# Value products of the rotary phases in two halves, batch 1's q behind the first maxima, a lag of 30 slots

**Profiler page.** The page is one execution under the profiler, slowest core; times in us unless marked ns, Lnnn a source line. Parts: engine busy times, 40 slices in busy tenths (PEclk is TensorE's granted clock), DMA queues, the critical chain, the costliest instruction groups (busy, mean ns, idle before and its releaser), DMA issues.

```text
span 317.0 us, 4583 instructions; the slowest of 8 cores (313.3 to 317.1 us)
## 1 busy us (share of the span) xinstructions
PE 273.5 (86%) x1448; PEld 84.2 (27%) x1448; DVE 240.3 (76%) x389; ACT 200.8 (63%) x425; POOL 129.7 (41%) x247
## 2 busy tenths in 40 slices
PE   6958658999998999989998999997888789998894
PEld 2422123222222232232223332232223133222212
DVE  3654957778798779848977899887999588986562
ACT  1152126678778768866765767875765276878871
POOL 4998530021100105231353148564766304545620
PEclk9986958799999999999999999999999799999999
DMA  5165006251561330520011200000000000000100
GB/s 142 51 170 159 21 1 169 65 168 33 220 152 53 98 109 1 126 77 2 0 44 60 91 19 2 1 2 3 0 4 0 1 3 2 1 2 0 37 0 33
DMA packets 12719, 16.80 MB, mean 53 GB/s; under 512 B 2156, under 2 KB 9004, under 8 KB 12556
## 3 DMA queue, kind: packets, MB, share of 16 engines
q1 hardware_dynamic: 12696, 16.52, 18.3%
HBM read 9.40 MB, written 6.82 MB: 51 GB/s over the span
## 4 chain that ended last, share of the span: by engine, by line
PE 55%; POOL 15%; DVE 12%; ACT 8%; issue 8%; DMA 1%; POOLq 0%; DVEq 0%; ACTq 0%
PE o_ps L580 14%; PE score_ps L550 12%; PE shift_ps L562 6%; DVE negmax L890 6%; ACT weights L737 5%; PE side_ps L667 5%; PE side_ps L674 5%; PE side_ps L613 3%; PE side_ps L594 2%; PE side_ps L655 2%; POOL roped L1196 2%; DVE weights L949 2%; POOL xn L1127 2%; POOL hidden L1184 2%; PE side_ps L641 1%
## 5 line engine op out<-in xcount | busy, mean ns | idle before, releaser
L890 DVE TENSOR_REDUCE negmax<-score_ps 128x1 f32<-128x512 f32 x256 | 164.0, 683 | 50.3 <-PE score_ps L550 49.4
L737 ACT ACTIVATE weights<-shift_ps 128x512 f32<-128x512 f32 x247 | 139.3, 600 | 65.4 <-PE shift_ps L562 63.9
L562 PE MATMUL shift_ps<-qt,kt 64*128 64x512 bf16 x247 | 85.9, 387 | 10.8 <-ACT weights L737 10.3
L550 PE MATMUL score_ps<-kt,qt 64*128 64x512 bf16 x256 | 85.5, 395 | 6.7 <-DVE negmax L890 5.4
L580 PE MATMUL o_ps<-weights,vt 128*32 128x512 f32 x512 | 69.2, 612 | 2.8 <-ACT o_sb L753 1.1
L949 DVE TENSOR_SCALAR weights<-weights 128x2048 f32<-128x2048 f32 x31 | 43.7, 1412 | 5.6 <-ACT weights L737 5.6
L550 PEld LDWEIGHTS score_ps<-kt,qt 64*128 64x128 bf16 x256 | 19.8, 95 | 98.4 <-DVE negmax L890 66.6
L1142 POOL CAST max_parts<-negmax 128x16 bf16<-128x16 f32 x16 | 4.0, 248 | 80.9 <-DVE negmax L890 80.8
L1196 POOL TENSOR_TENSOR roped<-roped 128x512 f32<-128x512 f32 (+2 forms) x24 | 23.0, 957 | 24.9 <-ACT roped L823 23.6
L562 PEld LDWEIGHTS shift_ps<-qt,kt 64*128 64x128 bf16 x247 | 18.9, 93 | 33.8 <-ACT weights L737 28.8
L823 ACT ACTIVATE roped<-side_ps,gate 128x128 f32<-128x128 f32 x64 | 18.3, 370 | 5.1 <-PE side_ps L674 5.1
(11 more groups left out here) (140 smaller groups left out, 281.0 us busy)
## 6 DMA issues: line engine op xcount, KB each, us to landing
kt<-k_dram SPq DMA_DIRECT2D x30, 96.0 KB, 2.5
qt<-q_dram SPq DMA_DIRECT2D x30, 96.0 KB, 2.5
w_ffn_sb<-in_w_ffn_dram SPq DMA_DIRECT2D x1, 1797.0 KB, 8.3
k_dram<-k_parts SPq DMA_DIRECT2D x8, 192.0 KB, 3.0
q_dram<-q_parts SPq DMA_DIRECT2D x8, 192.0 KB, 3.2
k_dram<-k_parts SPq DMA_DIRECT2D x8, 128.0 KB, 2.4
q_dram<-q_parts SPq DMA_DIRECT2D x8, 128.0 KB, 2.7
x_in<-in_x_dram SPq DMA_DIRECT2D x2, 256.0 KB, 4.7
```

Of the source, the lines that this page charges most:

```text
L550: pe.matmul(score_ps[:, u % SCORE_BANKS, :], qt[p % 2][row:row + ROWS, i // 2, 128 * tile:128 * tile + 128], kt[p % 2][row:row + ROWS, i / ...
L562: pe.matmul(to, kt[p % 2][row:row + ROWS, i // 2, 128 * tile:128 * tile + 128], qt[p % 2][row:row + ROWS, i // 2, :], start=True, stop=Tru ...
L737: act.activation(weights[:, QUAD * (quad % 2) + j, tile, :], shift_ring(u)[0], ACT.Exp, scale=SCALE).then_inc(weighed, 1)
L890: dve.tensor_reduce(negmax[:, n % 2, tile, i % 2, i // 2:i // 2 + 1], score_ps[:, u % SCORE_BANKS, :], AX.X, ALU.max, negate=True).then_in ...
```

**Starting point.**

| what | value |
|---|---|
| time, median of 3 runs (lowest to highest) | 320.98 us (320.38 to 321.59) |
| the profiled execution: its time; span of its slowest core | 319.12 us; 317.0 us |
| spans of the 8 cores | 313.3 to 317.1 us |
| mean granted TensorE clock of the 8 cores | 0.954 to 0.976 |
| PE, DVE, ACT, POOL busy | 273.5, 240.3, 200.8, 129.7 us |
| chain of work that ended last | PE 55%, POOL 15%, DVE 12%, ACT 8%, issue 8% |

**Task.**

```python
def layer(x):                                    # (16, 512, 128), 16 heads of 8
    xn = layernorm(x)
    return x + plain_attention(xn) + ffn_block(xn)

def plain_attention(x):
    q, k, v = split(x @ Wqkv.T)
    s = q @ k.T / sqrt(8)
    e = exp(clip(s - max(s), -50, 50))
    return (e / (sum(e) + 1e-6)) @ v @ Wout.T

def ffn_block(x):
    q, k, v = rope(x @ Wq), rope(x @ Wk_c @ Wk), x @ Wv_c @ Wv
    sa = softmax(q @ k.T / sqrt(8)) @ v @ Wo
    x = rmsnorm(x + sa)
    shared = swiglu(x @ W_shared_in) @ W_shared_out
    h = swiglu(x @ W1_shared)                    # 8 experts in 2 groups, the best 2 of the best group
    return rmsnorm(x + shared + sum_e(w[:, e] * (h @ W2_experts[e])))
```

**Patch.** Three things. Each value product of the two rotary phases is made in two instructions of 256 queries, the first two slots ahead of the second; the plain phases keep one of 512. In the tables the projections of batch 1 change places: `v0` and `v1` to slots 8 and 13, `q_rope` and `q_swap` to 22 and 24 (q's work on the other engines follows its table entries). The lag between score and shifted score goes from 27 to 30 slots, with all that is counted from it, and the transposes of the maxima move from the 19th to the 20th slot of their 16.

```diff
--- before.py
+++ after.py
@@ -62,7 +62,7 @@
 
 
 
-SHIFT_LAG = 27
+SHIFT_LAG = 30
 
 VALUE_LAG = 5
 
@@ -95,6 +95,14 @@
     return SHIFT_LAG + QUNITS * quad + QUAD * (tile + 1) + VALUE_LAG
 
 
+def value_steps(quad, tile):
+
+    at = value_slot(quad, tile)
+    if quad < B * QUADS:
+        return [(at - 2, quad, tile, slice(0, S // 2)), (at, quad, tile, slice(S // 2, S))]
+    return [(at, quad, tile, slice(0, S))]
+
+
 def heads_slot(p, gh):
 
     return value_slot(QUADS * p + 2 * gh + 1, NT - 1) + 1
@@ -108,10 +116,10 @@
 
     jobs = [(-20, "merge", 0), (-19, "xT", 0), (-18, "k_rope", 0), (-17, "k_swap", 0), (-16, "q_rope", 0),
             (-15, "q_swap", 0), (-14, "v0", 0), (-13, "v1", 0), (0, "xT", 1), (3, "k_rope", 1), (5, "k_swap", 1),
-            (8, "q_rope", 1), (10, "q_swap", 1), (22, "v0", 1), (25, "v1", 1)]
+            (8, "v0", 1), (13, "v1", 1), (22, "q_rope", 1), (24, "q_swap", 1)]
     for b in range(B):
         jobs += [(PLAIN_AT[b][0], "k_plain", b), (PLAIN_AT[b][1], "q_plain", b)]
-    jobs += [(QUNITS * n + 19, "max", n) for n in range(PHASES * QUADS)]
+    jobs += [(QUNITS * n + 20, "max", n) for n in range(PHASES * QUADS)]
     for k in range(OUTPUTS):
         p, half = min(k, PHASES - 1), k // PHASES
         jobs += [(heads_slot(p, gh) + OT_AFTER[p][gh] + half, f"oT{gh}", k) for gh in range(2)]
@@ -203,7 +211,7 @@
 
 
 def at_slot(table, slot):
-    return [(name, k) for at, name, k in table if at == slot]
+    return [entry[1:] for entry in table if entry[0] == slot]
 
 
 def need(eng, semaphore, value):
@@ -563,13 +571,13 @@
                           kt[p % 2][row:row + ROWS, i // 2, 128 * tile:128 * tile + 128],
                           qt[p % 2][row:row + ROWS, i // 2, :], start=True, stop=True).then_inc(shifted, 1)
 
-            def value(quad, tile):
+            def value(quad, tile, part):
                 p, gh, w = quad // QUADS, quad % QUADS // 2, quad % 2
                 if p < B:
                     pe.wait_ge(weighed, QUNITS * quad + QUAD * (tile + 1))
                 else:
                     pe.wait_ge(clipped, NT * (quad - B * QUADS) + tile + 1)
-                if tile == 0:
+                if tile == 0 and part.start == 0:
                     taken(pe, "v0", p % B)
                     taken(pe, "v1", p % B)
                     if w == 0:
@@ -577,11 +585,13 @@
                         need(pe, o_copied, copies(OUTPUTS - 1 if p + 1 == PHASES else p, 0) if gh else
                              copies(p - 1, 1) if p else 0)
                 for j in range(QUAD):
-                    mm = pe.matmul(o_ps[32 * j:32 * j + 32, :],
+                    mm = pe.matmul(o_ps[32 * j:32 * j + 32, part],
                                    vt[p][:, tile, QUAD * gh + j, 16 * w:16 * w + 32],
-                                   weights[:, QUAD * (quad % 2) + j, tile, :],
-                                   start=(w == 0 and tile == 0), stop=(w == 1 and tile == NT - 1))
-                mm.then_inc(valued, 1)
+                                   weights[:, QUAD * (quad % 2) + j, tile, part],
+                                   start=(w == 0 and tile == 0 and part.start == 0),
+                                   stop=(w == 1 and tile == NT - 1 and part.stop == S))
+                if part.stop == S:
+                    mm.then_inc(valued, 1)
 
             def side(name, k):
                 n = JOB_NUMBER[name, k]
@@ -700,7 +710,7 @@
             pe.wait_ge(rows_blank, 1)
             wake(WAKE_FIRST)
             second = [(at + EXPERTS_STEP, name, k) for at, name, k in JOBS if name[:3] == "exp"]
-            values = [(value_slot(quad, tile), quad, tile) for quad in range(PHASES * QUADS) for tile in range(NT)]
+            values = [step for quad in range(PHASES * QUADS) for tile in range(NT) for step in value_steps(quad, tile)]
             for slot in range(FIRST_SLOT, END_SLOT):
                 if 0 <= slot < ALL_UNITS:
                     score(slot)
@@ -712,8 +722,8 @@
                     partner(slot + 1)
                 if 0 <= slot - SHIFT_LAG < ALL_UNITS:
                     shift(slot - SHIFT_LAG)
-                for quad, tile in at_slot(values, slot):
-                    value(quad, tile)
+                for quad, tile, part in at_slot(values, slot):
+                    value(quad, tile, part)
                 for name, k in at_slot(second, slot):
                     experts_end(name, k)
                 for name, k in at_slot(JOBS, slot):
```

**After the run.** Slower: a run takes 7.1% more time than it did.

| what | before | after |
|---|---|---|
| time, median (lowest to highest) | 320.68 us (319.43 to 321.59) | 343.69 us (342.46 to 344.18) |
| ratio to before, 95% interval | | 1.0715 (1.0666 to 1.0763) |
| core 1, the slowest of both profiles: span | 317.1 us | 340.7 us |
| core 1: PE busy | 276.9 us | 299.6 us |
| core 1: DVE, ACT, POOL busy | 240.3, 200.9, 128.4 us | 241.6, 201.2, 127.4 us |

Only PE has clearly more to do, by 23 us. Lines of `before` 550, 562, 580, 737, 753, 890 are 558, 570, 588, 747, 763, 900 after the change.

What follows compares the result with a forecast made beforehand. In the rotary phases a short loop through three engines, not one engine, was taken as the bound. Savings of 5 (rotary phase 0), 1 (rotary phase 1) and 1 us (head) made 7 off 321: 314.0 us, range 309 to 319.5.

Steps and rivals of the forecast that it cites:

- Three more slots of lag cost nothing by themselves: Head and end: added slots are head slots filled by that time, and slots without a score at ScalarE's pace; 0 us.
- Value products in halves of 256 queries: Rotary phases: cutting the 1.06 us burst into two of about 0.55 us saves 5 us in phase 0, 1 in phase 1.
- the 5 that had been put: Rotary phase 0: 16 groups, each saving 0.3 us as four slots fall from 2.91 to 2.6 us; 5 us.
- What was forecast for rotary phase 1: Rotary phase 1: 16 x 0.08 = 1 us saved, with feed-forward matmuls also stalling the ring and PE nearly full.
- 0.1 had been put: Rotary phase 1: each split of a value product was taken to add about 0.1 us of PE work.
- q behind the first maxima: Head: the 3.35 us wait of the first maxima's transposes mostly goes; 1 us gained.
- q's chain: Head: batch 1's q work, some 5 us, expected to end just ahead of ScalarE's first exponential.
- The strongest way to a slower kernel: First shifted scores held 3 us by q's chain, plus 0.15 us PE per 32 doubled groups: 324 us; slower had chance 0.06.

**Why the prediction was wrong.**

The prediction was 314 us, 7 less than before; it came out 23 more, at 343.7 us, outside the range of 309 to 319.5. The main cause is the lag of 30 slots, a part of the change that was priced at nothing.

**"Three more slots of lag cost nothing by themselves": wrong, and the main cause.** With the lag at 30, the transposes of the maxima one slot later and nothing else changed, the kernel took 345.5 us against 320.2 (ratio 1.0796). What matters is that 30 is even. A score and a shifted score each fill 64 of the array's 128 rows, and the half is chosen by the parity of the unit. A slot s makes the score of unit s and the shifted score of unit s - lag. At 27 these lie on different halves and start together (264.28 and 264.28 us in the trace); at 30 they lie on the same half and run one behind the other (282.66 and 282.89). Each slot that stands alone between other matmuls then takes 0.53 in place of 0.32 us of PE, and PE of core 1 was busy for 299.6 in place of 276.9 us. In the changed kernel no two neighbouring matmuls on the same half started less than 0.22 us apart, 830 pairs on 8 cores, while 947 of 1770 pairs on different halves started within 0.02 us. Lags of 28 and 30 cost 5.5% and 8.0%, one of 31 costs 1.5%, and the whole change with 31 in place of 30 took 321.5 us in place of 343.7. The step that failed counted slots and the work in them and did not ask which rows a pair uses. The trace of the kernel before showed it: `score_ps` and `shift_ps` start in the same instant again and again, and both carry the shape 64*128. The changed kernel also had ACT wait more: 84.8 us for shifted scores in place of 63.7. Why a lag of 30 costs more than 28 is open; the difference stands mostly in rotary phase 0, 56.6 against 52.1 us on the mean of the cores.

**An odd lag is not free either.** Four more slots, from 27 to 31, cost 1.5%, 5 us. On the mean of the 8 cores 1.8 us of it stand ahead of the end of the first group of value products, 2.2 in rotary phase 0 (52.8 against 50.6), none in rotary phase 1 and 1.5 behind it. The end is a part of it: from the start of the last score to the end of the program core 1 took 34.9 us (319.6 - 284.7) in place of 31.0 (317.1 - 286.1), so that the end is longer by about one microsecond for each slot. The start of the program varies by itself: on that core the first score came 2.3 us earlier (21.1 against 23.4), which is not the work of the lag, and the first shifted score 1.5 us later (52.2 against 50.7). What makes rotary phase 0 longer was not traced. That the lag's length costs at all is a second miss of the same step, which had put it at nothing.

**Value products in halves of 256 queries, forecast 6 us: right in the loop, wrong in the sum.** The prediction had four slots of rotary phase 0 fall from 2.91 us to 2.6, 0.3 saved. The 2.91 was one good place and not the average, which was 3.17 us on core 1, but the saving held: with the halves alone the average was 2.90, the best places took 2.48, and the 16th group of value products ended 3.8 us earlier, against the 5 that had been put. At the end of the 17th, which closes the stage, 2.7 us were left. What was forecast for rotary phase 1, 1 us more, was a loss: on core 1, from the end of the 17th to the end of the 33rd group it was 67.9 us (174.70 - 106.80) in place of 65.9 (175.36 - 109.47). The kernel ended within the noise of before (ratio 0.9975, 0.9939 to 1.0012). Three things had been left out or set too low. The first half now stands two slots earlier and meets ScalarE's copy of the bank `o_ps`, for which PE waits 5.2 us in all in place of 1.1 on core 1; that the earlier start is what brings this wait is read from the trace and wasn't isolated. And a half is not half a burst: from its start to the next score it is 0.57 us (90.91 to 91.48, core 6), so that two are 1.14 against 1.00 (93.42 to 94.42), and there is one more change between shapes, where a score pair takes 0.30 to 0.32 us to the next value product but 0.22 to the next pair. Added up (an estimate), that is 0.24 us for each of 32 groups, where 0.1 had been put; PE's busy time does not show it, 60.4 us in rotary phase 1 at full clock against 60.2 before. And the clock fell. The three cores that kept the full clock in rotary phase 1 lost only 0.4 or 0.5 us there (66.3 or 66.4 against 65.9); each stretch of 3.4 us at half clock, of which three cores had one and two had two, cost 1 to 1.6 us more. So most of the 2.0 us that core 1 lost there is the clock. How the other two share in the rest, and in the gain of 1 us that did not come, wasn't isolated.

**q behind the first maxima, forecast 1 us: the mechanism right, the term too small.** Alone it took 317.9 us, 2.3 less than before (ratio 0.9944, 0.9919 to 0.9970). The wait of the first transposes fell from 3.35 to 0.39 us and the first exponential came 4.5 us earlier. The forecast let q's chain run until just ahead of the first exponential. With a lag of 30 that is what happened: ScalarE's first two roundings of q (48.03 and 49.92 us) stand ahead of the first exponential (50.46). With the lag left at 27 only the first rounding does, at 46.10, and the first exponentials follow it at 46.63.

**The strongest way to a slower kernel, as it had been put**, 324 us by q's late chain and by 0.15 us for each split group, named neither the cause nor the size.

**What to carry to other kernels.**

Where small matmuls share the array by rows, what is issued side by side is part of the kernel: write down which half each takes, and look whether a distance in a schedule (a lag, a ring, a prefetch) is bound to be odd. Read the pairs of equal start times in the trace before moving anything; they show an overlap that no busy share shows. And when a burst is cut and its first part moved ahead, ask which buffer it meets there and who still has to empty it.

**What the runs showed of the hardware.**

Two 64-row matmuls with 512 columns in bf16 that lie on different row halves start together, and the next two 0.22 us behind them; two that share a half never started less than 0.21 us apart, in any of the eight traces. With a pair that stands alone the shared half costs 0.21 us more, 0.53 in place of 0.32. The whole kernel moved by 5 to 7% with that alone (the estimate above for lags of 28 and 30).

The two halves also do not wait for each other's order. In the changed kernel the program has the shifted score of a slot ahead of the score of the next slot; on core 1 that next score, on the other half, started 0.1 us or more ahead of the shifted score in 58 of 225 slots, as at 68.80 and 69.03 us.

The clock dropped to half after stalls as short as 1.57 us (the halves alone) and 1.72 us. In the changed kernel, core 1, between 140 and 160 us it was granted 0.74 of full speed, where before it was 1.00. The stall and what followed, from the timeline of after:

```profile
145.28 0.64 PE L588 MATMUL o_ps<-weights,vt 128*32 128x256 f32 x8 [1.72 <-ACT o_sb L763]
...
146.43 2.07 PE L665 MATMUL side_ps<-x1T,w_ffn_sb 128*128 128x512 f32 x2
...
149.39 1.08 PE L588 MATMUL o_ps<-weights,vt 128*32 128x256 f32 x8
```

PE stood for 1.72 us, and the next projection took 2.07 us in place of 1.13 and the next half of a value product 1.08 in place of 0.64. This is a part of the 11.5 us that rotary phase 1 lost, on top of the even lag; with the lag at 30 alone that stage lost 6.2 us on core 1 (72.1 in place of 65.9), at full clock. It also spreads the cores: in the changed kernel core 3 spent 20 us of its span at half clock and ended at 331.5 us, core 1 spent 44 us there and ended at 340.7.
